# Attention in pairs of steps, with a head's output transposed by VectorE out of PSUM

### Which function is being tuned?

```python
def _L0_attn_ref(x, Wq, bq, Wk, bk, Wv, bv, Wo, bo):
    ...
    z = jnp.einsum('bqhd,bkhd->bhqk', q * scale, k)
    a = jax.nn.softmax(z, axis=-1)
    o = jnp.einsum('bhqk,bkhd->bqhd', a, v)
    return jnp.einsum('bqhd,hde->bqe', o, Wo) + bo
...
# second layer, in _L1_ffn_ref
    scores = jnp.einsum('bqhd,bkhd->bhqk', q, k) / jnp.sqrt(jnp.float32(D))
    attn = jax.nn.softmax(scores, axis=-1)
    ctx = jnp.einsum('bhqk,bkhd->bqhd', attn, v).reshape(B, N, E)
```

### What was edited?

TensorE takes two steps at a time. The order for steps x and x+1 is: key scores, both query halves, key scores, first query half, values of x, values of x+1, second query half. Query scores use three banks (0, 1, 6) instead of two, bank 1 for the second half of every step. ScalarE's copy of a head's output and TensorE's two transposes are gone. VectorE transposes the 128 x 256 output itself, in blocks of 32 x 32, out of bank 7 into SBUF (`OT`), takes the reciprocals and multiplies in one instruction instead of two; it does this at the start of the next head's first step instead of after its fifth. The rows then lie in another order among the blocks, so ScalarE's `copy_cx` writes its output in a permuted order, and the output projection waits for the copies accordingly. The list of semaphores loses `o_turned`; the rest of the diff:

```diff
@@ -175,8 +175,8 @@
         MS = at([P, 4, 32], BF16)
         MT = at([P, 4, 32], BF16)
         os_at = cur[0]
-        OS = at([P, 2, S // 4], F32)
-        RC = at([P, 2, 4], F32)
+        OT = at([P, S // 4], F32)
+        RC = at([P, 8], F32)
         CX = at([P, 8, B * D], F32)
         mark = cur[0] = max(cur[0], os_at + 8 * G)
 
@@ -471,6 +471,7 @@
 
         NV = 8 * NH
         ALEAD, BLEAD = 16, 2
+        SQ_BANK, SQ_BACK = ((0, 1), (6, 1)), ((4, 2), (4, 2))
 
         def steps(eng, body):
 
@@ -492,16 +493,15 @@
             last.then_inc(sem("cx_turned"), 1)
 
         def attn_pe(pe, l):
-            def scores_q(i, x):
+            def scores_q(i, x, half):
                 s, qb = x // 8 % 4, x % 8
-                if qb == 0:
+                if x % 8 == 0 and half == 0:
                     pe.wait_ge(sem(f"kq_{s}"), 96 * i + 96 * (x // 32 + 1))
-                first = isinstance(i, int) and 32 * i + x == 0
-                for half in range(2):
-                    if not first:
-                        pe.wait_ge(sem("max_part"), 64 * i + 2 * x + half - 1)
-                    pe.matmul(PS[:, half, :], KQ[1][s][0:KA, qb * P:(qb + 1) * P],
-                              KQ[0][s][0:KA, half * 512:(half + 1) * 512], start=True, stop=True).then_inc(sem("sq_done"), 1)
+                n, back = 2 * x + half, SQ_BACK[x % 2][half]
+                if not (isinstance(i, int) and 64 * i + n < back):
+                    pe.wait_ge(sem("max_part"), 64 * i + n - back + 1)
+                pe.matmul(PS[:, SQ_BANK[x % 2][half], :], KQ[1][s][0:KA, qb * P:(qb + 1) * P],
+                          KQ[0][s][0:KA, half * 512:(half + 1) * 512], start=True, stop=True).then_inc(sem("sq_done"), 1)
 
             def scores_k(i, x):
                 s, kb = x // 8 % 4, x % 8
@@ -526,32 +526,31 @@
                                      start=kb == 0, stop=kb == 7)
                 last.then_inc(sem("pv_done"), 1)
 
-            def turn_out(i, h):
-                if at_start(i, 4 * i + h):
-                    return
-                pe.wait_ge(sem("o_evac"), 4 * i + h + 1)
-                if not (isinstance(i, int) and 4 * i + h < 1):
-                    pe.wait_ge(sem("norm_done"), 4 * i + h)
-                for k in range(2):
-                    last = pe.transpose(PS[:, 6, k * P:(k + 1) * P], OS[:, h % 2, k * P:(k + 1) * P], ident[:, :])
-                last.then_inc(sem("o_turned"), 1)
-
             pe.wait_ge(sem("qk_evac"), NJ)
             pe.wait_ge(sem("v_evac"), NB)
             for a in range(ALEAD):
-                scores_q(0, a)
+                for half in range(2):
+                    scores_q(0, a, half)
                 if a >= ALEAD - BLEAD:
                     scores_k(0, a - (ALEAD - BLEAD))
 
             def body(i, v0):
-                for x in range(32):
-                    if v0 is None or v0 + x + BLEAD < NV:
+                for x in range(0, 32, 2):
+                    more_k = v0 is None or v0 + x + BLEAD < NV
+                    more_q = v0 is None or v0 + x + ALEAD < NV
+                    if more_k:
                         scores_k(i, x + BLEAD)
-                    if v0 is None or v0 + x + ALEAD < NV:
-                        scores_q(i, x + ALEAD)
+                    if more_q:
+                        scores_q(i, x + ALEAD, 0)
+                        scores_q(i, x + ALEAD, 1)
+                    if more_k:
+                        scores_k(i, x + BLEAD + 1)
+                    if more_q:
+                        scores_q(i, x + ALEAD + 1, 0)
                     values(i, x)
-                    if x % 8 == 2:
-                        turn_out(i, x // 8 - 1)
+                    values(i, x + 1)
+                    if more_q:
+                        scores_q(i, x + ALEAD + 1, 1)
 
             steps(pe, body)
 
@@ -560,22 +559,14 @@
             pe.wait_ge(sem("norm_done"), NH // 2)
             for j in range(4):
                 turn_cx(pe, j)
-            turn_out(NV // 32 - 1, 3)
 
         def copy_cx(act, j):
             g, k = j // DC, j % DC
             act.wait_ge(sem("cx_turned"), j + 1)
-            act.activation(CXT[:, k, g * G:(g + 1) * G], PS[0:DH, j, :], ACT.Copy).then_inc(sem("cxT_ready"), 1)
+            dst = CXT[:, k, g // 2 * S:(g // 2 + 1) * S].rearrange("p (j c w) -> p c j w", j=4, c=8)[:, g % 2 * 4:g % 2 * 4 + 4]
+            act.activation(dst, PS[0:DH, j, :].rearrange("p (c j w) -> p c j w", c=4, j=4), ACT.Copy).then_inc(sem("cxT_ready"), 1)
 
         def attn_act(act, l):
-            def evac(i, h):
-                if at_start(i, 4 * i + h):
-                    return
-                act.wait_ge(sem("pv_done"), 32 * i + 8 * (h + 1))
-                if not (isinstance(i, int) and 4 * i + h < 2):
-                    act.wait_ge(sem("o_turned"), 4 * i + h - 1)
-                act.activation(OS[:, h % 2, :], PS[:, 7, 0:S // 4], ACT.Copy).then_inc(sem("o_evac"), 1)
-
             def body(i, v0):
                 for x in range(32):
                     act.wait_ge(sem("sk_done"), 32 * i + x + 1)
@@ -583,14 +574,11 @@
                         act.wait_ge(sem("pv_done"), 32 * i + x - 7)
                     act.activation(PR[:, x % 8, :].rearrange("p (a b) -> p a b", a=2),
                                    PS[:, 2 + 2 * (x % 2):4 + 2 * (x % 2), :], ACT.Exp).then_inc(sem("k_taken"), 1)
-                    if x % 8 == 0:
-                        evac(i, x // 8 - 1)
 
 
             for n in ("00", "01", "10", "11"):
                 act.wait_ge(sem("qk_stored" + n), QK_STORED)
             steps(act, body)
-            evac(NV // 32 - 1, 3)
             for j in range(4):
                 copy_cx(act, j)
 
@@ -635,7 +623,7 @@
                 s, qb = x // 8 % 4, x % 8
                 for half in range(2):
                     v.wait_ge(sem("sq_done"), 64 * i + 2 * x + half + 1)
-                    v.tensor_reduce(MH[:, s, qb, half:half + 1], PS[:, half, :], AX, ALU.max).then_inc(sem("max_part"), 1)
+                    v.tensor_reduce(MH[:, s, qb, half:half + 1], PS[:, SQ_BANK[x % 2][half], :], AX, ALU.max).then_inc(sem("max_part"), 1)
                 if qb == 7:
                     v.wait_ge(sem("max_part"), 64 * i + 2 * x + 2)
                     if not (isinstance(i, int) and 32 * i + x < 32):
@@ -653,18 +641,21 @@
                     c = CX[:, :, HD * (4 * i + h):HD * (4 * i + h + 1)]
                 else:
                     c = CX[:, :, bass.ds(4 * HD * i + HD * h, HD)]
-                return c.rearrange("p (j k) d -> p k j d", j=4)
+                return c
 
             def normalise(i, h):
                 if at_start(i, 4 * i + h):
                     return
-                o = PS[:, 6, 0:S // 4].rearrange("p (k j c) -> p k j c", k=2, j=4)
-                v.wait_ge(sem("o_turned"), 4 * i + h + 1)
-                v.reciprocal(RC[:, :, :], o[:, :, :, HD]).then_inc(sem("rc_ready"), 1)
+                v.wait_ge(sem("pv_done"), 32 * i + 8 * (h + 1))
+                if not (isinstance(i, int) and 4 * i + h < 1):
+                    v.wait_ge(sem("norm_done"), 4 * i + h)
+                v.transpose(OT[:, :], PS[:, 7, 0:S // 4]).then_inc(sem("o_evac"), 1)
+                o = OT[:, :].rearrange("p (c d) -> p c d", c=8)
+                v.wait_ge(sem("o_evac"), 4 * i + h + 1)
+                v.reciprocal(RC[:, :], o[:, :, HD]).then_inc(sem("rc_ready"), 1)
                 v.wait_ge(sem("rc_ready"), 4 * i + h + 1)
-                for k in range(2):
-                    last = v.tensor_tensor(cx_at(i, h)[:, k], o[:, k, :, 0:HD], RC[:, k, :].unsqueeze(2).broadcast_to([P, 4, HD]), ALU.mult)
-                last.then_inc(sem("norm_done"), 1)
+                v.tensor_tensor(cx_at(i, h), o[:, :, 0:HD], RC[:, :].unsqueeze(2).broadcast_to([P, 8, HD]), ALU.mult)\
+                 .then_inc(sem("norm_done"), 1)
 
             for a in range(ALEAD):
                 reduce_max(0, a)
@@ -673,12 +664,12 @@
 
             def body(i, v0):
                 for x in range(32):
+                    if x % 8 == 0:
+                        normalise(i, x // 8 - 1)
                     if v0 is None or v0 + x + ALEAD < NV:
                         reduce_max(i, x + ALEAD)
                     if x % 8 == 2 and (v0 is None or v0 + x + ALEAD - 8 < NV):
                         turn_max(i, (x + ALEAD) // 8 - 1)
-                    if x % 8 == 4:
-                        normalise(i, x // 8 - 1)
 
             steps(v, body)
             normalise(NV // 32 - 1, 3)
@@ -729,7 +720,7 @@
             for j in range(4, NG * DC):
                 turn_cx(pe, j)
             for b in range(NB):
-                pe.wait_ge(sem("cxT_ready"), 2 * (b // 4) + 2)
+                pe.wait_ge(sem("cxT_ready"), 4 * (b // 8) + 2 * (b % 2) + 2)
                 pe.wait_ge(sem("cxT_ready"), min(b % 8 + 1, 8))
                 if b >= 8:
                     pe.wait_ge(sem("wo_added"), b - 7)
```

(2 more changed lines are left out.)

### What does the profiler show before the change?

How to read it: one execution, slowest core, us unless ns; L and a number is a source line. 1 busy time by engine, 2 the same in 40 slices (tenths; PEclk the granted TensorE clock), 3 DMA queues, 4 the chain that set the end, 5 groups by cost and what they waited for, 6 DMA issues and landing times. The chain is left out here.

```text
span 1585.8 us, 24217 instructions
## 1 busy us (share of the span) xinstructions
PE 1305.9 (82%) x7808; PEld 720.1 (45%) x7808; DVE 789.4 (50%) x1746; ACT 677.3 (43%) x943; POOL 281.0 (18%) x470
## 2 busy tenths in 40 slices
PE   3859999999976999383495999999999961999960
PEld 2432333333364999330351233333345751899960
DVE  3757888888451000244775788888830141000012
ACT  3505666666722333044150666666663220444310
POOL 3540000000004000310081000110001016000026
PEclk9978999999976999787595999999999965999985
DMA  6130111111314555202022011111001013455533
GB/s 83 42 118 21 32 32 30 30 30 31 124 47 132 158 169 150 70 1 60 40 84 76 27 34 32 31 31 30 21 2 31 0 43 102 115 165 172 173 120 107
DMA packets 67756, 110.69 MB, mean 70 GB/s; under 512 B 19448, under 2 KB 41356, under 8 KB 67436
## 3 DMA queue, kind: packets, MB, share of 16 engines
q1 hardware_dynamic: 60220, 92.62, 19.9%
q0 software_dynamic: 7296, 16.66, 4.1%
q10 hardware_dynamic: 176, 0.59, 0.1%
HBM read 78.60 MB, written 30.93 MB: 69 GB/s over the span
## 5 line engine op out<-in xcount | busy, mean ns | idle before, releaser
L638 DVE TENSOR_REDUCE arena<-PS 128x1 f32<-128x512 f32 x768 | 494.0, 685 | 118.7 <-PE PS L503 112.4
L584 ACT ACTIVATE arena<-PS 128x1024 f32<-128x1024 f32 x384 | 382.6, 1026 | 133.6 <-PE PS L513 132.7
L503 PE MATMUL PS<-arena 96*128 96x512 bf16 x768 | 259.4, 403 | 36.4 <-DMA arena<-qparts 28.0
L525 PE MATMUL PS<-arena 128*32 128x256 f32 x3072 | 246.3, 393 | 0.3
L513 PE MATMUL PS<-arena 99*128 99x512 bf16 x768 | 235.5, 389 | 3.0 <-ACT arena L584 2.7
L1036 DVE COPY arena<-PS 128x192 f32<-128x192 f32 x68 | 24.3, 358 | 353.0 <-PE PS L975 353.0
L964 PE MATMUL PS<-arena 96*128 96x256 f32 x816 | 186.5, 385 | 0.2 <-ACT arena L1004 0.2
L503 PEld LDWEIGHTS PS<-arena 96*128 96x128 bf16 x768 | 75.1, 98 | 213.4 <-DVE arena L638 134.6
L964 PEld LDWEIGHTS PS<-arena 96*128 96x128 f32 x816 | 155.0, 193 | 22.2 <-issue 0.8
L975 PE MATMUL PS<-arena 128*128 128x192 f32 x816 | 137.9, 326 | 0.0
L975 PEld LDWEIGHTS PS<-arena 128*128 128x128 f32 x816 | 134.3, 190 | 1.7
(11 more groups left out here) (161 smaller groups left out, 1183.3 us busy)
## 6 DMA issues: line engine op xcount, KB each, us to landing
arena<-in_moe_w SPq DMA_DIRECT2D x68, 576.0 KB, 4.3
arena<-xsort POOLq DMA_DIRECT2D x34, 192.0 KB, 5.0
ysort<-arena SPq DMA_DIRECT2D x34, 192.0 KB, 4.1
kparts<-arena SPq DMA_DIRECT2D x24, 192.0 KB
qparts<-arena SPq DMA_DIRECT2D x24, 192.0 KB
arena<-kparts SPq DMA_DIRECT2D x48, 96.0 KB
arena<-qparts SPq DMA_DIRECT2D x48, 96.0 KB
xsort<-zrow SPq DMA_DIRECT2D x1, 3648.0 KB, 22.1
```

The source lines that it names most:

```text
L503: pe.matmul(PS[:, half, :], KQ[1][s][0:KA, qb * P:(qb + 1) * P], KQ[0][s][0:KA, half * 512:(half + 1) * 512], start=True, stop=True).then_ ...
L525: last = pe.matmul(PS[VW * j:VW * (j + 1), 7, 0:S // 4], VS[:, s, kb, :], PR[:, x % 8, j * (S // 4):(j + 1) * (S // 4)], start=kb == 0, st ...
L584: act.activation(PR[:, x % 8, :].rearrange("p (a b) -> p a b", a=2), PS[:, 2 + 2 * (x % 2):4 + 2 * (x % 2), :], ACT.Exp).then_inc(sem("k_t ...
L638: v.tensor_reduce(MH[:, s, qb, half:half + 1], PS[:, half, :], AX, ALU.max).then_inc(sem("max_part"), 1)
```

### How fast was the old version?

| | |
|---|---|
| time, median of 3 | 1591.34 us (1586.14 to 1591.35) |
| profiled execution: its time / its span | 1587.82 us / 1585.8 us |
| busy, share of span | PE 82%, PE weight loads 45%, DVE (VectorE) 50%, ACT (ScalarE) 43%, POOL 18% |
| values (L525) of the two layers, first to last start | 131.0 to 432.5 us and 873.3 to 1176.1 us |
| query scores' maxima, L638 | DVE 494.0 us, 768 instructions |
| exponentials, L584 | ACT 382.6 us, 384 instructions |
| query scores L503 / key scores L513 / values L525 | PE 259.4 / 235.5 / 246.3 us |

### What did the forecast say?

TensorE set the pace; after the change VectorE (11.9 us a head) was to limit beside it (four pairs 11.36). About 12.25 us a head instead of 12.92 was to save about 30 us: 1562 us, range 1545 to 1582.

### Faster or slower?

Change in run time: +0.58%.

| | before | after |
|---|---|---|
| time, median | 1591.34 us (1586.14 to 1592.1) | 1600.65 us (1598.29 to 1603.11) |
| span of the profiled execution | 1585.8 us | 1599.1 us |

The ratio is 1.0058, 95% interval 1.0039 to 1.0076: the change makes the kernel slower by about 0.6%, where 1562 us was forecast.

The account below looks back on a forecast made before the run.

Parts of the forecast that it names:

- The passage into and out of the 32-column matmuls: In attention's values on TensorE: about 0.25 us beyond streaming, paid once for each two steps after the change.
- A pair needs 2.84 us, four of them 11.36: TensorE's time for two attention steps: about 2.84 us instead of 3.11, four pairs 11.36 a head, its transposes gone.
- VectorE's transpose takes about 0.4 us and its normalising 1.0 us: After each head: 256 elements transposed in about 0.4 us by the reductions' rate; 1.0 us with hand-over and wider multiply.
- a transpose of 1.5 us: VectorE's 32-bit transpose of a whole head: 13.1 us or more a head, about 1600 us; slower given 0.06.
- a second passage between neighbouring values: If two neighbouring groups of values on TensorE still pay the passage, only about 10 us are gained.
- After normalising, the query half waits about 0.9 us: After VectorE normalises a head, the last query half of the pair waits about 0.9 us for its bank.
- 12.25 us a head, 30 us saved on 48 heads: Following TensorE and VectorE through four pairs: about 12.25 us a head; 48 heads save 0.65 us each, about 30 us.

### Why was the prediction wrong?

The main cause of the measured outcome: the second query halves all share one PSUM bank (bank 1), and in the new order TensorE wants that bank again about 0.87 us after it began to fill it, but gets it only after 1.17 us, when VectorE has reduced it. So a pair of steps takes 3.15 us, no less than the two single steps of 1.56 us that it replaces. The saving of the pairs is spent on that wait, while VectorE's longer normalising after each head is paid in full: 13.17 us a head instead of 12.92, 1600.65 us instead of 1591.34. With only the bank assignment changed (in a kernel whose loop over heads is written out) the ordinary pair took 2.84 us, and the run went from 1588.59 to 1573.82.

Behind it stands a second limit of nearly the same length, and the forecast had neither. With the bank's wait alone taken away (one query half issued later in the pair) a head still took 13.10 us, held by the row of maxima that the key scores need; with only that row made earlier (VectorE turns the maxima after two reductions of a head instead of six) it took 13.26 us, held by the bank; with both moves it took 12.23, and the kernel 1559.21.

Point by point:

- **The passage into and out of the 32-column matmuls costs about 0.25 us, and pairs pay it half as often.** Right in size. The values of two steps took 1.00 us together where those of one had taken 0.59, so a second block of values costs its streaming, some 0.4 us, and little else. The Trainium skill, "TensorEngine Tiling (Array Packing)", Key Properties, says that changing the tiling mode drains TensorE; the trace fits that, with 0.59 + 0.59 against 1.00 us. The values are also 32-bit where the scores are bf16, and no run tells the two reasons apart.
- **A pair needs 2.84 us, four of them 11.36.** This is the step that failed. 2.84 was the sum of TensorE's work, and the forecast put the wait for bank 1 in an ordinary pair at nothing; it had one only in the pair after normalising. The last half of a pair goes into bank 1, and the next pair's second half wants the same bank. In the changed kernel's trace that last half starts at 247.61 us, its reduction begins 0.43 us later and takes 0.69, and the next half into the bank starts at 248.78, 1.17 us after the first. From there key scores, a query half and the values of two steps take 1.97 us back to where the circle began, 3.15 in all. A head has three such pairs, and 3 x 0.31 us make the whole 0.92 between 12.25 and 13.17. Moving one query half behind the second key scores spaces the two uses of the bank evenly, and the ordinary pair then took 2.84 us, as forecast.
- **VectorE's transpose takes about 0.4 us and its normalising 1.0 us.** Right: 0.45 and 1.04 us, though the rate of the reductions (2.58 us for four of 512 elements) that was to give the 0.4 gives 0.32. The Trainium skill, "VectorE: DVE Perf Modes", on the TRN2 errata, gives 120 cycles plus one for each element out of PSUM at 0.96 GHz; for 256 elements that is an estimate of 0.39 us, and the measured 0.45 decides. The forecast's one way to a slower kernel was a transpose of 1.5 us, which would have made 13.1 us a head and about 1600 us. The kernel landed on that figure by another way, the wait for the bank, and that is a coincidence. Nor was there a second passage between neighbouring values.
- **After normalising, the query half waits about 0.9 us.** The size was right: the long pair, the one after normalising, took 3.72 us in the changed kernel and 3.67 with both moves made, 0.88 and 0.83 over 2.84. In the changed kernel normalising is paid in full: with most of the transpose left out it was 0.28 us shorter and a head 0.28 us shorter. It hangs on the banks, though: with the loop written out the long pair took 3.53 us, and with the banks also taken in turn 3.24.
- **12.25 us a head, 30 us saved on 48 heads.** 13.17 us were measured. The forecast's figure is what the same work gives in a better order: with the query half later and the maxima turned earlier a head took 12.23 us and the kernel 1559.21 us, while VectorE did all of its new work. The 48 heads are not alike either: the last two of each layer, with no query scores ahead, gained 5.4 us together, and the other 44 lost 11.1. (By its own figures the forecast saves 0.67 us a head and 32 in all, not 0.65 and 30; that changes nothing here.)
- **A limit that was not looked for:** the row of maxima. With the bank's wait gone, the first key scores of a head waited 0.7 us for a DMA that starts only when VectorE has turned the maxima, six reductions into the head, and whose data was used 4.4 us after that turn. This is why the later query half alone gave only 8.2 us. In the changed kernel the bank's wait covers it: the earlier turn alone left the kernel at 1602.44 us.

What each part of the change did, as far as the runs separate it: VectorE's normalising at the start of the next head, with the steps left single, made the kernel 29.5 us slower than before, and the pairs with their third bank took 20.2 of that back. In single steps the next head's values waited 0.31 us for bank 7 and the following step was 0.6 us longer than the others; removing ScalarE's copy and TensorE's transposes did not pay for that. How much of this comes from the longer work and how much from its new place was not tried.

### What carries over to other kernels?

For each buffer, go round the whole circle of one period: fill, start of the reader, its end, the next fill, and then all that the filling engine does until it fills this buffer again. A rotation in which one buffer is used twice a period is only as good as the shorter of its two gaps; moving one instruction, or taking the buffers strictly in turn, brought the pair from 3.15 to 2.84 us here. When such a wait goes, ask for the next one at nearly the same length: here one held a head at 13.26 us and the other at 13.10, and two fixes that gave 8 and -2 us alone gave 41 together.

### What did the runs show that was not expected?

- Writing out the loop over four heads made the changed kernel 12 us faster (1588.59 against 1600.65 us), at the same order and banks. On VectorE 0.35 us pass from the start of the reciprocal to the start of the multiply in the loop (249.41 to 249.76), where the output's address depends on the loop's counter, and 0.24 us written out. The changed kernel shows the same by itself: its first three and its last heads in a layer are normalised outside the loop, by the same code with fixed addresses, and there it is 0.24 us, and the second to fourth head take 12.97 us. Around each turn of the loop the transpose comes another 0.5 us later. The kernel before pays less for its loop: 12.92 us a head inside and 12.79 outside, and some 0.3 us at a turn.
- In a layer's last two heads, where no query scores are left that could wait for a bank, pairs of steps paid: 14.2 and 14.5 us for the two heads in the two layers, where single steps took 17.04.
- A DMA of a few rows, on-chip source and destination, was first used 4.4 us after the transpose that released it (253.92 to 258.35 in the kernel with the later half; the issuing of its four transfers alone took 3.05 us). The Trainium skill, "DMA: Bandwidth & Descriptors", Anatomy of one DMA, gives about 2 us fixed for one transfer on GpSimd's path, mostly completion; the trace here shows the whole way of four on SyncE's, and no run shows that of one.
